# Rounding kept through fp32 transposes in a quantised feed-forward phase, with its work dealt anew to ScalarE and GpSimd

## What was changed

In the last phase the large constant stays in the rounded numbers while TensorE transposes them, now as fp32 instead of bf16, and ScalarE subtracts it in the eviction from PSUM. ScalarE also does the rounding of the first product (before: three GpSimd operations), and scales the outputs into a tile y, which GpSimd adds to X (before: VectorE did both in one operation per tile). GpSimd normalises chunk c+2 in body c. VectorE computes the output factor dd one body later than before, forms both input factors in one operation, and folds the division by 127 into the operation that clips the maximum. The first chunk is normalised and rounded in the last chunk of the third phase.

```diff
...
+        class Quant:
+            def __init__(self, st):
+                self.xn, self.dev = sb(st, "xn4", [P, CT, D]), sb(st, "dev4", [P, CT, 1])
+                self.xr = sb(st, "xr4", [P, CT, D])
+                self.a1, self.r1, self.dgu = sb(st, "a1", [P, CT]), sb(st, "r1", [P, CT]), sb(st, "dgu", [P, 2, CT])
+                self.s_xn, self.s_norm, self.s_r1, self.s_xr, self.s_dgu = (
+                    sem(st, n) for n in ("s4_xn", "s4_norm", "s4_r1", "s4_xr", "s4_dgu"))
+            def norm(self, pool, c):
+                if not (isinstance(c, int) and c == 0):
+                    pool.wait_ge(self.s_xr, c)
+                normalise(pool, self.s_norm, self.dev, self.xn, c, self.s_xn)
+            def largest(self, dve, me, c):
+                dve.wait_ge(self.s_xn, c + 1)
+                me.done(dve.tensor_reduce(self.a1[:, :], self.xn[:, :, :], AX.X, ALU.max, apply_absolute_value=True))
+                me.wait()
+                me.done(dve.tensor_scalar(self.a1[:, :], self.a1[:, :], 1e-5, 1.0 / 127.0, ALU.max, ALU.mult))
+                me.wait()
+                dve.reciprocal(self.r1[:, :], self.a1[:, :]).then_inc(self.s_r1, 1)
+            def rounded(self, act, c):
+                act.wait_ge(self.s_r1, c + 1)
+                for j in range(CT):
+                    ins = act.activation(self.xr[:, j, :], self.xn[:, j, :], ACT.Copy, bias=ROUND, scale=self.r1[:, j:j + 1])
+                ins.then_inc(self.s_xr, 1)
+            def scales(self, dve):
+                wide = [P, 2, CT]
+                dve.tensor_tensor(self.dgu[:, :, :], self.a1[:, :].rearrange("p (a t) -> p a t", a=1).to_broadcast(wide),
+                                  mean_w[:, 0:2].rearrange("p (a t) -> p a t", t=1).to_broadcast(wide), ALU.mult).then_inc(self.s_dgu, 1)
...
+            QUANT = {4: "q_norm", 11: "q_largest", 12: "q_rounded"}
...
+                    if last and v in QUANT:
+                        do(QUANT[v], 0, 0, 0)
...
+                        if (stage, j) == ("up", 1) and downs:
+                            do("factor", 0, c - 1)
                     if more:
                         do("scales", 0, c + 1)
                     if ups:
                         do("largest", 0, c)
+                    if more:
+                        do("xT", 0, c + 1)
+                    if further:
+                        do("norm", 0, c + 2)
...
+                                pe.wait_ge(quant.s_xr, c + 1)
                                 XT.wait_free(pe, c)
                                 for q in range(CT):
-                                    ins = pe.transpose(XT.bank(0)[:, q * 64:(q + 1) * 64].bitcast(bf16), xq[:, q, :], identb[:, :])
+                                    ins = pe.transpose(XT.bank(0)[:, q * P:(q + 1) * P], quant.xr[:, q, :], ident[:, :])
...
-                                pe.wait_ge(s_qb, n + 1)
+                                pe.wait_ge(s_qr, n + 1)
                                 T.wait_free(pe, n)
                                 for k in range(4):
-                                    ins = pe.transpose(T.bank(j)[:, k * 64:(k + 1) * 64].bitcast(bf16),
-                                                       qb[:, j, k * P:(k + 1) * P], identb[:, :])
+                                    ins = pe.transpose(T.bank(j)[:, k * P:(k + 1) * P], qr[:, j, k * P:(k + 1) * P], ident[:, :])
...
+                                    quant.rounded(act, c)
                                 positive(act, U.full, c * CT)
                                 XT.wait_full(act, c)
-                                act.copy(xqT[:, :, :].rearrange("p t d -> p (t d)"), XT.bank(0)[:, 0:256].bitcast(bf16)).then_inc(XT.free, 1)
+                                act.activation(xqT[:, :, :].rearrange("p t d -> p (t d)"), XT.bank(0)[:, :], ACT.Copy,
+                                               bias=-ROUND).then_inc(XT.free, 1)
...
-                                act.wait_ge(s_qr, n + 1)
-                                act.activation(qb[:, j, :], qr[:, j, :], ACT.Copy, bias=-ROUND).then_inc(s_qb, 1)
-                            elif stage == "down":
                                 act.wait_ge(s_down, n + 1)
                                 T.wait_full(act, n)
-                                act.copy(qT[:, j, :], T.bank(j)[:, 0:256].bitcast(bf16)).then_inc(T.free, 1)
+                                act.activation(qT[:, j, :], T.bank(j)[:, :], ACT.Copy, bias=-ROUND).then_inc(T.free, 1)
+                            elif stage == "add":
+                                act.wait_ge(s_down, n + 2 * CT)
+                                act.wait_ge(s_dd, c + 1)
+                                act.sem_inc(s_turn, 1)
+                                positive(act, s_added, c)
+                                for q in range(CT):
+                                    ins = act.activation(y[:, q, :], Y[:, q * D:(q + 1) * D], ACT.Copy, scale=dd[:, q:q + 1])
+                                ins.then_inc(s_scaled, 1)
...
-                            positive(pool, s_r1, c)
-                            normalise(pool, s_norm, dev, xn, c, s_xn)
-                            pool.wait_ge(s_r1, c + 1)
-                            me.done(pool.tensor_tensor(xr[:, :, :], xn[:, :, :],
-                                                       wide(r1[:, :].rearrange("p (t a) -> p t a", a=1)), ALU.mult))
-                            me.wait()
-                            me.done(pool.tensor_tensor(xr[:, :, :], xr[:, :, :], wide(shift[:, 0:1, :]), ALU.add))
-                            positive(pool, XT.full, c)
-                            me.wait()
-                            pool.tensor_tensor(xq[:, :, :], xr[:, :, :], wide(shift[:, 0:1, :]), ALU.subtract).then_inc(s_xq, 1)
-                        run4(pool, do, me.clear)
-                        me.wait()
+                            rows4 = bass.ds(c * CT, CT)
+                            if stage == "norm":
+                                quant.norm(pool, c)
+                            elif stage == "add":
+                                pool.wait_ge(s_scaled, c + 1)
+                                pool.sem_inc(s_begun, 1)
+                                pool.tensor_tensor(X[:, rows4, :], X[:, rows4, :], y[:, :, :], ALU.add).then_inc(s_added, 1)
...
-                                me.done(dve.tensor_scalar(r2[:, :], r2[:, :], 127.0, None, ALU.mult))
...
-                                    dve.wait_ge(Y.free, c + 1)
-                                me.wait()
-                                me.done(dve.tensor_scalar(dd[:, :], a2[:, :], mean127[:, 2:3], None, ALU.mult))
-                                positive(dve, s_qb, n)
+                                positive(dve, T.full, n)
                                 for q in range(CT):
                                     dve.tensor_scalar(qr[:, q, :], pr[:, q, :], r2[:, q:q + 1], ROUND,
                                                       ALU.mult, ALU.add).then_inc(s_qr, 1)
-                            elif stage == "add":
-                                dve.wait_ge(s_down, n + 2 * CT)
-                                for q in range(CT):
-                                    ins = dve.scalar_tensor_tensor(X[:, n + q, :], Y.bank(0)[:, q * D:(q + 1) * D], dd[:, q:q + 1],
-                                                                   X[:, n + q, :], ALU.mult, ALU.add)
-                                ins.then_inc(Y.free, 1)
+                            elif stage == "factor":
+                                positive(dve, s_scaled, c)
+                                dve.tensor_scalar(dd[:, :], a2[:, :], mean_w[:, 2:3], None, ALU.mult).then_inc(s_dd, 1)
...
```

More of the change, by code:

```diff
@@ L1112, in __init__ @@
                 self.ones = sb(st, "ones4", [P, P])
-                self.absum, self.mean, self.scale = (sb(st, n, [P, NQ]) for n in ("absum", "meanw", "scalew"))
+                self.absum, self.scale = (sb(st, n, [P, NQ]) for n in ("absum", "scalew"))
                 self.wt = nat[:, 8192:8704]
@@ L1132, in scales @@
                 dve.wait_ge(self.s_sum, 1)
-                me.done(dve.tensor_scalar(self.mean[:, :], got[:, 0:NQ], 1.0 / (I1 * D), 1e-5, ALU.mult, ALU.max))
+                me.done(dve.tensor_scalar(mean_w[:, :], got[:, 0:NQ], 1.0 / (I1 * D), 1e-5, ALU.mult, ALU.max))
                 me.wait()
-                dve.reciprocal(self.scale[:, :], self.mean[:, :]).then_inc(self.s_scale, 1)
-                me.done(dve.tensor_scalar(mean127[:, :], self.mean[:, :], 1.0 / 127.0, None, ALU.mult))
+                dve.reciprocal(self.scale[:, :], mean_w[:, :]).then_inc(self.s_scale, 1)
             def round(self, pool, n):
@@ L1218, in kernel_program @@
         q_n = [sb(top, "wgate_n", [P, I1 // P, D]), sb(top, "wup_n", [P, I1 // P, D]), sb(top, "wdown_n", [D, I1])]
-        WQ, mean127 = [sb(top, n, [P, 4, P], bf16) for n in ("WQg", "WQu", "WQd")], sb(top, "mean127", [P, 3])
```

(99 more changed lines are left out.)

2 lines of the change are left out of this document (removed).

## The program it belongs to

```python
def _weight_quant(w):
    scale = 1.0 / jnp.clip(jnp.mean(jnp.abs(w)), 1e-05)
    return jnp.clip(jnp.round(w * scale), -1.0, 1.0) / scale
def _act_quant(x):
    scale = 127.0 / jnp.clip(jnp.max(jnp.abs(x), axis=-1, keepdims=True), 1e-05)
    return jnp.clip(jnp.round(x * scale), -128.0, 127.0) / scale
def _bitlinear(x, w):
    return jnp.einsum('bsi,oi->bso', _act_quant(x), _weight_quant(w))
def _L1_ffn_ref(x, w_gate, w_up, w_down):      # 128 -> 512 -> 128
    gate = jax.nn.silu(_bitlinear(x, w_gate))
    up = _bitlinear(x, w_up)
    return _bitlinear(gate * up, w_down)
...
x = x + _L1_xattn_ref(_layernorm(x, axis=-1), ctx_512, itok_BxS2xS_0_7, L1_xattn_proj_in, L1_xattn_proj_out)
x = x + _L1_ffn_ref(_layernorm(x, axis=-1), L1_ffn_w_gate, L1_ffn_w_up, L1_ffn_w_down)
```

## Where the time went without the edit

| what | before |
|---|---|
| time, median of 3 | 1162.09 us (1160.78 to 1162.36) |
| profiled execution: time, span | 1162.08 us, 1160.4 us |
| TensorE (PE) busy | 1049.5 us, 90% of the span |
| VectorE (DVE) busy | 855.7 us, 74% |
| GpSimd (POOL) busy | 612.9 us, 53% |
| ScalarE (ACT) busy | 584.9 us, 50% |
| granted TensorE clock, mean | 0.935 of 2.4 GHz |

### Profiler output for the unedited kernel

How to read it: one execution, slowest core, us unless ns; L and a number is a source line. 1 busy time by engine, 2 the same in 40 slices (tenths; PEclk the granted TensorE clock), 3 DMA queues, 4 the chain that set the end, 5 groups by cost and what they waited for, 6 DMA issues and landing times. The chain is left out here.

```text
span 1160.4 us, 20843 instructions
## 1 busy us (share of the span) xinstructions
PE 1049.5 (90%) x6287; PEld 812.6 (70%) x6287; DVE 855.7 (74%) x1808; ACT 584.9 (50%) x1047; POOL 612.9 (53%) x547
## 2 busy tenths in 40 slices
PE   3899999999998599999999999999799999993766
PEld 3677777777777587877878787878678888870333
DVE  4566766767666667777677777778689999985996
ACT  2343344344342456655565656655455555642665
POOL 3540550451330256565656556556479899985541
PEclk9799999999999799999999999999899999995555
DMA  5520000000000153222222223122000000000000
GB/s 140 141 59 8 14 16 7 14 15 7 16 5 1 38 161 112 69 87 72 81 66 99 71 84 100 54 91 74 9 1 1 1 0 0 0 1 1 19 27 27
DMA packets 72420, 51.87 MB, mean 45 GB/s; under 512 B 38404, under 2 KB 57094, under 8 KB 72374
## 3 DMA queue, kind: packets, MB, share of 16 engines
q1 hardware_dynamic: 71110, 50.45, 15.1%
q10 hardware_dynamic: 1264, 0.85, 0.3%
HBM read 49.04 MB, written 2.24 MB: 44 GB/s over the span
## 5 line engine op out<-in xcount | busy, mean ns | idle before, releaser
L1025 POOL TENSOR_TENSOR act<-act,WB 128x512 f32<-128x512 f32 (+1 forms) x176 | 227.0, 1292 | 185.6 <-ACT act L987 185.5
L1059 DVE TENSOR_TENSOR HL<-bank,HH 128x512 fp32r<-128x512 f32 x192 | 132.5, 690 | 104.1 <-ACT HH L992 100.5
L992 ACT CAST HH<-bank 128x512 fp32r<-128x512 f32 x192 | 112.7, 587 | 117.2 <-DVE bank L1055 107.4
L636 POOL TENSOR_TENSOR QB<-QH,one 128x512 bf16<-128x512 f32 x64 | 65.0, 1041 | 190.5 <-ACT QH L594 190.3
L987 ACT ACTIVATE act<-bank 128x512 f32<-128x512 f32 x192 | 115.5, 602 | 52.4 <-PE bank L926 46.3
L1055 DVE TENSOR_TENSOR bank<-bank,act 128x512 f32<-128x512 f32 x192 | 132.5, 690 | 8.1 <-POOL act L1025 6.3
L1396 ACT ACTIVATE HH<-bank 128x512 fp32r<-128x512 f32 x128 | 76.8, 600 | 81.5 <-PE bank L1349 80.4
L1212 POOL TENSOR_TENSOR masked<-same,chl 128x512 fp32r<-128x512 f32 x64 | 84.1, 1315 | 17.2 <-DVE same L1203 17.2
L1446 DVE SCALAR_TENSOR_TENSOR HL<-bank,HH 128x512 fp32r<-128x512 f32 x128 | 83.3, 678 | 2.9 <-ACT HH L1396 2.6
L1427 POOL TENSOR_TENSOR acc<-acc,part 128x512 f32<-128x512 f32 x56 | 78.6, 1404 | 7.4 <-DVE part L1454 7.4
L537 PE MATMUL bank<-st_v,PT 128*64 128x130 f32 x1024 | 75.3, 286 | 6.4 <-DVE On L694 4.8
(11 more groups left out here) (246 smaller groups left out, 2658.5 us busy)
## 6 DMA issues: line engine op xcount, KB each, us to landing
WB<-wmem SPq DMA_DIRECT2D x64, 256.0 KB, 3.2
WB<-wmem SPq DMA_DIRECT2D x32, 170.0 KB
X<-in_x SPq DMA_DIRECT2D x4, 512.0 KB, 10.4
st_t<-in_ctx SPq DMA_DIRECT2D x16, 128.0 KB, 2.8
st_v<-in_ctx SPq DMA_DIRECT2D x64, 32.0 KB, 2.1
nat<-in_L_ffn_W SPq DMA_DIRECT2D x4, 512.0 KB
nat<-in_itok_BxS2xS SPq DMA_DIRECT2D x16, 128.0 KB, 3.5
nat<-in_ctx SPq DMA_DIRECT2D x16, 128.0 KB, 7.6
```

The lines of the kernel that those rows point to most:

```text
L992: act.copy(HH[0:m, v % HD, :], U2.bank(v)[0:m, :]).then_inc(s_hi, 1)
L1025: pool.tensor_tensor(act1[0:m, v % HD, :], act1[0:m, v % HD, :], WB[0:m, s % SLOTS, :], ALU.mult).then_inc(s_gated, 1)
L1059: dve.tensor_tensor(HL[0:m, v % HD, :], U2.bank(v)[0:m, :], raw(HH[0:m, v % HD, :]), ALU.subtract).then_inc(U2.free, 1)
```

## Forecast, written ahead of the run

VectorE, busy 19.47 of 20 us, was taken to bound the last phase, with the ScalarE–TensorE row close behind after the change. Start -8, bodies -12, tail +1: 1162 - 8 - 12 + 1 = 1143 us, between 1132 and 1155.

## Measured

Run time went down by 1.3%.

The kernel takes 1146.86 us in the median (1146.05 to 1147.37) against 1162.22 us before in the same runs: a ratio of 0.9866, 95% interval 0.9852 to 0.9881, or 15.4 us less. The profiled spans are 1145.6 and 1160.4 us, so 14.8 us less.

The account below looks back on a forecast made before the run.

Parts of the forecast that it names:

- start: Last phase's start: normalising, maximum and rounding of the first chunk move earlier; transposes begin about 1048.5 instead of 1056.48, 8 us less.
- bodies: Last phase: each body takes 10.2 us instead of 11.96, 1.75 us less in each of seven, 12 us.
- the tail: End of the last phase: scaling, then a GpSimd addition (1.04 us), replaces one fused operation: 1 us more.
- VectorE's own work: Last-phase body: VectorE loses output additions, factor 127 and two small operations, leaving an estimated 9.2 us without waits.
- The estimate of 9.3 us for the row at 2.4 GHz: Last-phase body: ScalarE's rounding, then transposes, eviction and scaled outputs in one row take 9.3 us at 2.4 GHz.
- this hold-up: Last-phase bodies: GpSimd's normalising may hold up VectorE's requantising; no separate size given.
- The multiplication by 127: Last-phase body: VectorE loses the separate factor 127, put at 0.77 us.
- the strongest way to the other side: Last phase: fp32 transposes stay at 1.2 GHz, ScalarE–TensorE row 13.5 us a body, adding 11 us: 1166 us; slower 0.06.
- the 11 us that the prediction gave the same row at the low clock: Last-phase body: ScalarE's rounding, then transposes, eviction and scaled outputs in one row take about 11 us.
- Its 10 us of TensorE work a body: Last-phase body: fp32 transposes add 2.5 us, making TensorE's work at 1.2 GHz some 10 of 12 us.
- the early work would find room because other work had fallen away: Third phase's last chunk: it takes in the first chunk's normalising, maximum and rounding, as similar work has just fallen away.
- The outputs: Last-phase body: VectorE loses the output additions, 4 x 0.28 = 1.1 us.

## Review

### Why the prediction was right in the time and partly wrong in its terms

The prediction was 1143 us, between 1132 and 1155; the kernel took 1146.86 us, 15.4 less than before. Three of its terms were off, and one cost stood in no term: start and bodies gave less than said, 3.3 us were lost ahead of the last phase, and the tail gained where a loss was said. That the time came out within 4 us is in part luck, as these errors offset each other.

**The main cause.** Before, VectorE was busy 19.47 of 20 us in the steady last phase, and a body of 4 tiles took 11.95 us. Once VectorE is relieved, a row in which ScalarE and TensorE wait for each other in turn sets the time. The change shortens both. The fp32 transposes alone, put into the kernel before, left VectorE at 19.30 of 20 us, the body at 12.1 us and the kernel at 1160.5 us (0.9990 of before, 0.9980 to 0.9999). The whole change without the fp32 transposes of the second product left VectorE 5.8 of 20 us of room, the row (with the rounding and scaling that ScalarE takes over) at 12.1 us a body, and the kernel at 1159.5 us (0.9987, 0.9976 to 0.9998). Together they bring a body to 10.52 us and the kernel to 0.9866. So the gain in the bodies is that of neither part: it needs both. Of the work dealt anew, only the outputs and the first chunk were put back by themselves; what the others gave (normalising two chunks ahead, the output factor a body later, the joined factors) was not separated.

**The bodies: said 10.2 us each and 12 us in seven; measured 10.52 us in the steady five and 7.9 us in seven.** That the row of ScalarE and TensorE would set the pace after the change was right: from 1100 to 1120 us VectorE has 2.5 of 20 us free, and the chain goes through ScalarE's rounding, outputs, silu and evictions and TensorE's transposes. VectorE's own work, said to be 9.2 us a body, was 8.8 in the steady five. The estimate of 9.3 us for the row at 2.4 GHz was near: the shortest bodies take 9.64 and 9.74 us. Two things were missed in size. The first two bodies together gained only 0.7 us (21.66 to 20.94), at a clock of 0.66 in that stretch; the sum had given them the full gain. And the steady bodies are not alike. The shortest, 9.64 us, has a clock of 1.00, the other four 0.70 to 0.85. In the two that take over 11 us VectorE's requantising runs beside GpSimd's normalising (3.25 us for four operations, 1.67 with GpSimd idle), and the longest of all, 11.40 us, also has the lowest clock, 0.70. The prediction named this hold-up and counted it only roughly.

That hold-up also explains a misread price. The multiplication by 127 was put at 0.77 us, the mean of its row. The timeline of the kernel before shows it in a steady body, ending with a GpSimd operation (1114.30 + 1.04 = 1115.34), and in a later body in which GpSimd had run out of work:

```profile
1114.30 1.04 POOL L159 TENSOR_TENSOR xn<-xn,dev 128x512 f32<-128x512 f32 x1
...
1114.50 0.87 DVE L1697 TENSOR_SCALAR r<-r 128x4 f32<-128x4 f32 x1
...
1137.88 0.17 DVE L1697 TENSOR_SCALAR r<-r 128x4 f32<-128x4 f32 x1
```

So some 0.6 us of the mean was a wait for GpSimd. Taking the operation out did not take the wait out: it shows now in the requantising, whose mean over 1060 to 1145 us was 479 ns before and over 1060 to 1130 us is 594 ns now. The Trainium skill, page "SBUF — State Buffer", section "Who interferes with whom", says that VectorE in a two-port mode, which `tensor_scalar` can enter, contends with GpSimd for a shared pair of ports: whichever issues first has them for its whole instruction, and the other is blocked. The durations here agree with that (3.25 us against 1.67); that these operations ran in such a mode, no row shows.

**The rise of TensorE's work at the low clock: the strongest way to the other side.** It was to cost 13.5 us a body if the fp32 transposes stayed at 1.2 GHz. They did not: from 1080 to 1140 us the granted clock (1.00 is 2.4 GHz, 0.50 is 1.2) was 0.50 before and 0.81 to 0.93 after. No run kept all of them at 1.2 GHz, so the 13.5 us was not measured; nor does it fit the 11 us that the prediction gave the same row at the low clock. Its 10 us of TensorE work a body was low as well: its own rows give 8.6 + 2.5 = 11.1 us. At the clock that was granted TensorE was busy 7.4 us a steady body. The higher clock gained nothing while VectorE was full (0.76 and still 12.1 us a body with the fp32 transposes alone), but it may matter in the row: with ScalarE's four subtractions kept in its list, yet no longer ahead of the transposes, the clock was 1.00 from 1080 to 1120 us and a body took 10.75 us, against 12.1 us at 0.59 with bf16 transposes waiting for these subtractions. How these 1.35 us divide between the hand-over and the clock stays open.

**The start: said 8 us less; the idle time shrank by 7.9 us, but 1.7 us were paid back in the phase before.** From VectorE's last result of the third phase to the first transposes it is 0.78 us instead of 8.70. The step that failed is that the early work would find room because other work had fallen away: the third phase's last chunk takes 34.29 us instead of 32.56. GpSimd has no idle time there until 1038 us, with the normalising (3.4 us from 1028.27 on) among its work. Normalising and rounding the first chunk at the start of the last phase instead, with all the rest of the change, gave the 1.7 us back, had 6.25 us at the start, and took 1148.8 us. So the early work is worth about 2 us; the rest of what the start gained, 8.70 to 6.25 us, comes mostly from ScalarE's rounding (1.3 us) in place of three GpSimd operations (3.3 us).

**A cost that nobody looked for: 3.3 us ahead of the last chunk of the third phase.** The change drops a tile of 12 bytes a partition in the second phase, and what lies behind it moves by 32 bytes. One group of that phase's matmuls then takes 396 ns instead of 389 (others moved by -4 to +4 ns), and its seven chunk intervals 357.2 us instead of 355.2. With an unused tile in the old place that group took 390 ns, the intervals 355.5 us, and the kernel 1143.8 us; the third phase's last chunk then came in 2.1 us earlier. So the shift of the tiles accounts for about 2 of the 3.3 us. The other 1.2 us are within what the stretch differs by itself: with the third phase and all before it as they were, it took 1009.77 us with the fp32 transposes alone put into the kernel before, and 1011.65 in the kernel before itself.

**The tail: said 1 us more; measured 3.6 us less.** The added GpSimd operation is there (1.26 us), but the prediction looked at this operation alone and not at what stands before it in the last two bodies. ScalarE's subtractions are gone from the last chain: with them kept in ScalarE's list the tail takes 21.55 us instead of 18.92, and with bf16 transposes behind them 23.3. And VectorE no longer requantises the last chunk behind the output additions of the chunk before it; with the additions back on VectorE the tail takes 19.9 us.

**The outputs: said to take 1.1 us a body off VectorE.** Put back on VectorE, they made a body 11.0 us with VectorE at 18.94 of 20 us, and the kernel 1149.9 us, 3.0 us more. So this part keeps VectorE off the limit, but a body gains 0.5 us by it and not 1.1: the scaled outputs now stand in ScalarE's row.

### What to carry to other kernels

Where one engine is full, work out what the next row of waits would take, with the work that it is to receive, before pricing the relief: here that row took 12.1 us where the full engine had taken 11.95, and either part of the change alone gave 0.1% where both gave 1.3%. A small operation with a mean far above its shortest time may be a wait in disguise, and removing it may, as here, only move the wait. Work moved into an earlier phase has to be priced there, in the length of the stretch that receives it.

### What the runs showed of the hardware

A shift of 32 bytes in where operands lie in SBUF changed one group of fp32r matmuls from 389 to 396 ns in the mean, and seven chunk intervals of their phase from 355.2 to 357.2 us; adding 12 unused bytes a partition brought them to 390 ns and 355.5 us.

In the kernel before, with bf16 transposes, the clock from 1100 to 1120 us was 0.50, and 0.59 in the changed kernel with bf16 transposes of the second product. With fp32 transposes of the second product it was 0.76 in the kernel before, 0.93 in the changed one, and 1.00 in the changed one with ScalarE's subtractions kept beside it. A group of four fp32 transposes took 1.08 us at the low clock and 0.66 us at the high one.
